# PSUM of an attention stage divided as four banks for the exponentials' scores and three slots for the maxima's scores, instead of three and four

## The chip, the core and the metric

The kernel runs on one core of one Trainium2 chip. A core has five engines with a queue each: TensorE (PE, matrix products; its weight loads are listed apart as PEld), VectorE (DVE), ScalarE (ACT), GpSimd (POOL) and SyncE (SP, which here only starts transfers). They wait for one another through semaphores. TensorE writes its results into PSUM, which has eight banks of 128 partitions x 512 float32 values; a matmul with 512 columns fills one bank, and VectorE or ScalarE reads it from there. The metric is the device time of one execution in microseconds (us); lower is better.

## The reference

The input x has 2 sequences of 2048 tokens with 512 features; cond has one vector of 128 values for each sequence. One transformer layer is computed and its result added to x:

- a conditioned RMS norm: x times 1/rms(x), times a gain and plus a bias that are linear functions of cond
- attention with 16 heads of 32 features: q, k and v are projections of the normed x; for each head softmax(q k^T / sqrt(32)) v over all 2048 keys; then a projection with Wo, and the sum with x
- a second conditioned norm and a SwiGLU block with 2048 hidden features, and again the sum

The reference is in float32; the softmax subtracts the maximum of each row of scores.

## The kernel before

The program has three parts. `project_attend` (lines 47 to 799) first projects eight chunks of 512 tokens to q, k and v, split into a high and a low part, and keeps them in DRAM. Then it runs the attention, which the change touches. `feed` (from line 802) does the output projection and SwiGLU.

**Stages.** The attention has 32 stages (`STAGES`, line 55): 2 sequences x 4 groups of 4 heads x 4 chunks of 512 queries. Stage c computes, for its 512 queries and 4 heads, two kinds of scores:

- The maxima's scores, 64 matmuls of 128 queries x 512 keys (`scores`, lines 686 to 696). VectorE reduces each to one maximum for each query (`reduce`, line 553). Only the maxima are kept.
- The exponentials' scores, 64 matmuls of 128 keys x 512 queries (`scores_T`, lines 678 to 684; 16 blocks of keys times 4 heads). The maximum is already subtracted there, by an additional row of the operand (`rows`). ScalarE takes the exponential into `prob` (line 457); `times_v` multiplies it with v (line 712; 8 matmuls for 2 blocks of keys, 16 records in the trace), and GpSimd adds pairs of exponentials (line 218) and lets a transfer accumulate the sum (line 224), for the denominators.

**The order.** The maxima must be known before the exponentials, so in stage c TensorE interleaves the exponentials' scores of stage c with the maxima's scores of the stage ahead. A stage has eight periods (`PERIODS`). In a period TensorE issues the 16 score matmuls in a list written out by hand (`ORDER`, lines 68 and 69), and then `times_v` for two blocks of keys. Call the maxima's scores of a period m0 to m7, the exponentials' e0 to e7, the reductions r0 to r7, and the periods p0 to p7. The order is

```
m0 e0 m1 e1 e2 m2 e3 m3 m4 m5 e4 e5 m6 e6 m7 e7 | times_v
```

Some periods hold more. At the end of p3 the denominators of the stage before are summed on TensorE into a maxima slot (line 723), and VectorE copies them (line 575) and takes their reciprocal in four pieces, one at the end of each of p4 to p7 (line 581). In p6, after r3, the last maximum of the next stage is there: VectorE negates the maxima (line 559). p7 begins with their transpose into a maxima slot (line 701), which VectorE copies (line 568) and SP sends to the operand (line 341); the next stage begins on TensorE when that transfer has landed (line 733). Stage 30 has maxima's scores only up to the middle of p6, and stage 31 has none.

**PSUM.** In the attention the eight banks are `sT` (3 banks, exponentials' scores), `o_ps` (1, the product with v) and `smax` (4 slots of one bank, maxima's scores, transposes and denominators). Everything written into `smax` is an item with a running number, and item k lies in slot k modulo `MSLOTS`:

```
pe.wait_ge(smax_free, item + 1)
```

`smax_free` starts at `MSLOTS` and grows by one with each reduction or copy, so item k waits until item k - 4 has been read. TensorE takes its instructions in order: a score that waits holds up all that is behind it, exponentials' scores too.

The score of exponential n of a stage (n from 0 to 63) lies in bank n modulo 3 and waits for exponential n - 3 (lines 182 to 188). Since 64 is no multiple of 3, the last one, n = 63, lies in bank 1 and waits for exponential 61.

In the last projected chunk (`last_chunk`, lines 763 to 790) the maxima's scores of stage 0 are mixed in, six to each tile of the projection in three pairs, and go through the same slots.

Of the kernel before, what the change touches and what calls it, by code (L numbers as in the profile page):

```python
# [12 lines left out]
P = 128  # L13
# [3 lines left out]
CH = 512  # L17
# [29 lines left out]
def project_attend(nc, xT, cT, wT, modT, mod_bias, ones_in, ident_in, qk_scr, v_scr, o_scr, mod):  # L47
# [16 lines left out]
    PERIODS = MT // 2  # L64
    PER = MAXES // PERIODS
    EXPS = MT * HG
    MSLOTS = 4
    ORDER = ("max", "exp", "max", "exp", "exp", "max", "exp", "max", "max", "max", "exp", "exp",
             "max", "exp", "max", "exp")
    QUARTER = MT // HG  # L70
# [5 lines left out]
    with ExitStack() as ctx:  # L76
        rig = Rig(nc, ctx, "p2")
# [35 lines left out]
        vbuf.append(rig.sb("vbuf1", [P, MT, P]))  # L113
        o_sb = rig.sb("o_sb", [P, 2, CH])
        den_sb = rig.sb("den_sb", [P, CH])
        sT = rig.ps("sT", [P, 3, CH])
        o_ps = rig.ps("o_ps", [P, CH])
        smax = rig.ps("smax", [P, MSLOTS, CH])

# [33 lines left out]
        exp_done = rig.sem("exp_done")  # L153
# [24 lines left out]
        def den_item(c):  # L178

            return first_item(c) + ((DEN_PERIOD + 1) * PER if left(c) >= 1 else 0)  # L180

        def s_bank(n):

            return 1 if n == EXPS - 1 else n % 3

        def s_before(n):

            return {0: -4, 1: -1, 2: -2, EXPS - 1: EXPS - 3}.get(n, n - 3)

        with nc.Block() as block:  # L190

            @block.gpsimd
            def _(pool):
# [11 lines left out]
                def add_pair(c, j):  # L205
                    pool.wait_ge(exp_done, c * EXPS + 2 * HG * (j + 1))
                    at = 2 * j % TILES
                    if j < 2:

                        if c > 1:  # L210
                            pool.wait_ge(smax_free, den_item(c - 1) + MSLOTS + 1)
                        out = total[:, c % 2, j, :, :]
# [31 lines left out]
            def _(sp):  # L244
# [93 lines left out]
                def send_rows(c, item):  # L338

                    sp.wait_ge(smax_free, item + MSLOTS + 1)  # L340
                    sp.dma_start(qbuf[c % 4][ROWS:AUG, :, :].bitcast(F32)
# [42 lines left out]
            def _(act):  # L384
# [63 lines left out]
                def chunk(c):  # L448
                    for n in range(EXPS):
                        i, h = n // HG, n % HG  # L450
                        act.wait_ge(sT_ready, c * EXPS + n + 1)
                        if h == 0 and not (c == 0 and i < TILES):

                            act.wait_ge(pv_done, c * MT + i - TILES + 1)
                            if i % 2 == 0:
                                act.wait_ge(pair_added, c * PERIODS + (i - TILES) // 2 + 1)
                        act.activation(prob[:, i % TILES, h, :], sT[:, s_bank(n), :], ACT.Exp,  # L457
                                       scale=SCALE).then_inc(exp_done, 1)
                        if n == 2 * HG - 1 and c > 0:
                            evacuate(c - 1)  # L460
# [6 lines left out]
            def _(dve):  # L467
# [88 lines left out]
                def negate(s, item):  # L556

                    dve.wait_ge(smax_free, item + MSLOTS + 1)
                    dve.tensor_reduce(negmax[:, :].bitcast(F32R), part[:, :, :], AX_X, ALU.max,
# [3 lines left out]
                def copy_rows(s, item, slot):  # L563

                    if s > 0:
                        dve.wait_ge(rows_in, s * 16)
                    dve.wait_ge(smax_ready, item + 1)
                    dve.tensor_copy(rows[:, :], smax[0:HG * QT, slot, 0:P])\
                        .then_inc(smax_free, 1)
# [7 lines left out]
                def invert(piece, item):  # L577
                    if piece == 0:
                        dve.wait_ge(smax_free, item + MSLOTS + 1)
                    cols = slice(piece * P, (piece + 1) * P)  # L580
                    dve.reciprocal(den_sb[:, cols], den_sb[:, cols]).then_inc(inverted, 1)

                def chunk(c):
# [3 lines left out]
                    for p in range(PERIODS):  # L587
                        if p == PERIODS - 1 and rest >= 1:
                            copy_rows(c + 1, item + at, (item + at) % MSLOTS)
                            at += 1  # L590
# [39 lines left out]
            def _(pe):  # L630
# [47 lines left out]
                def scores_T(c, n):  # L678

                    i, h = n // HG, n % HG  # L680
                    if not (c == 0 and n < 3):
                        pe.wait_ge(exp_done, c * EXPS + s_before(n) + 1)
                    pe.matmul(sT[:, s_bank(n), :], kbuf[c // CPB % 2][:, h, i * P:(i + 1) * P],  # L683
                              qbuf[c % 4][:, h, :], start=True, stop=True).then_inc(sT_ready, 1)

# [43 lines left out]
                def chunk(c):  # L729
# [6 lines left out]
                    for p in range(PERIODS):  # L736
                        if p == PERIODS - 1 and rest >= 1:
                            transpose_max(c + 1, item + at, (item + at) % MSLOTS)
                            at += 1
                        x, n_s = p * PER, p * 2 * HG  # L740
                        for step in ORDER:
                            if step == "exp":
                                scores_T(c, n_s)
                                n_s += 1
                            else:
                                if x < REST and rest >= 1:
                                    scores(c + 1, EARLY + x, item + at, (item + at) % MSLOTS)
                                    at += 1
                                elif x >= REST and rest >= 2:
                                    scores(c + 2, x - REST, item + at, (item + at) % MSLOTS)  # L750
                                    at += 1
                                x += 1
                        if p == 0 and c > 0:
                            for i in range(MT - 2, MT):
                                times_v(c - 1, i)
                        elif p > 0:
                            for i in range(2 * p - 2, 2 * p):
                                times_v(c, i)
                        if p == DEN_PERIOD and c > 0:
                            denominators(c - 1, item + at, (item + at) % MSLOTS)  # L760
                            at += 1
# [443 lines left out]
def build(nc, xT, cT, wT, modT, mod_bias, woT, w_blocks, ones_in, ident_in, out):  # L1205
    qk_scr = nc.dram_tensor("qk_scr", (2, 2, GROUPS, B, CPB, P, CH), F32).ap()
    v_scr = nc.dram_tensor("v_scr", (B, L // P, P, D), F32).ap()
    o_scr = nc.dram_tensor("o_scr", (GROUPS, B, CPB, P, CH), F32).ap()
    with nc.sbuf_tensor("mod", [P, B, 4, KT], F32) as mod:
        project_attend(nc, xT, cT, wT, modT, mod_bias, ones_in, ident_in, qk_scr, v_scr, o_scr, mod)  # L1210
        feed(nc, xT, woT, w_blocks, ones_in, o_scr, out, mod)
# [43 lines left out]
```

## Time and profile before

| | |
|---|---|
| time, median of 3 runs | 3174.78 us (3173.25 to 3175.18) |
| the profiled execution: its own time | 3174.38 us |
| its span in the trace | 3172.6 us |
| TensorE busy (matmuls) | 3041.2 us, 96% |
| VectorE busy | 2048.4 us, 65% |
| ScalarE busy | 1403.7 us, 44% |
| GpSimd busy | 1607.9 us, 51% |
| DVE line 553, reductions, 2048 | 1248.4 us |
| ACT line 457, exponentials, 2048 | 1060.0 us |
| PE line 694, maxima's scores, 2048 | 756.7 us |
| PE line 683, exponentials' scores, 2048 | 746.3 us |

The span is the time from the first to the last instruction that the profiler recorded; the execution's own time is 1.8 us longer. The shares are means over the whole program. The attention lies between about 332 and 1922 us. Matmuls overlap one another in the trace, since each is shown until its last result is out; the pitch from one start to the next is what a matmul costs TensorE. An idle time in square brackets after an instruction is that of its engine just before it, with what ended it.

### The profile page before, as it was taken

How to read it: one execution, taken by the hardware profiler on the slowest of the kernel's cores; microseconds unless marked ns; L12 is line 12 of the kernel's file. 1: busy time of each engine (PE TensorE's matmuls, PEld its weight loads, DVE VectorE, ACT ScalarE, POOL GpSimd, SP SyncE). 2: the span in 40 equal slices, each digit the busy share in tenths (PEclk: the TensorE clock that was granted, in tenths of full speed). 3: DMA queues.
4: the chain of work that ended last, by engine and by line, in shares of the span. 5: the costliest groups of instructions: out<-in, count | busy, mean ns of one | idle time of the engine just before them, and what ended most of it. 6: DMA issues, size and time to landing. Idle time of an engine off the chain costs nothing. (4 is left out here: it accounts for less than half of the span.)

```text
span 3172.6 us, 39187 instructions
## 1 busy us (share of the span) xinstructions
PE 3041.2 (96%) x14960; PEld 2034.0 (64%) x14960; DVE 2048.4 (65%) x2815; ACT 1403.7 (44%) x2505; POOL 1607.9 (51%) x528
## 2 busy tenths in 40 slices
PE   6999999999999999999999994899999989999999
PEld 5778555555555555555555533688888867888887
DVE  5557888988888888888898833733333365333333
ACT  3221566667666666666666661411111132111111
POOL 2000688888888888888888882221211122211110
PEclk9999999999999999999999997999999999999999
DMA  5474678888888888888887665010010121010001
GB/s 183 175 241 157 144 158 175 168 173 177 164 176 168 173 173 170 173 170 170 175 168 160 140 134 176 14 46 20 20 40 33 47 99 40 20 40 20 20 0 53
DMA packets 123370, 376.98 MB, mean 119 GB/s; under 512 B 11584, under 2 KB 28864, under 8 KB 96464
## 3 DMA queue, kind: packets, MB, share of 16 engines
q0 software_dynamic: 27648, 201.34, 31.7%
q1 hardware_dynamic: 95568, 173.57, 18.8%
q8 instruction: 98, 1.61, 0.2%
q14 instruction: 56, 0.46, 0.0%
HBM read 114.53 MB, written 58.72 MB: 55 GB/s over the span
## 5 line engine op out<-in xcount | busy, mean ns | idle before, releaser
L553 DVE TENSOR_REDUCE p_part<-p_smax 128x1 f32<-128x512 f32 x2048 | 1248.4, 678 | 117.0 <-PE p_smax L694 113.0
L457 ACT ACTIVATE p_prob<-p_sT 128x512 f32<-128x512 f32 x2048 | 1060.0, 604 | 479.9 <-PE p_sT L683 449.5
L218 POOL TENSOR_TENSOR p_pair_sum<-p_prob 128x2048 f32<-128x2048 f32 x192 | 899.9, 4687 | 73.8 <-ACT p_prob L457 42.9
L694 PE MATMUL p_smax<-p_kbuf,p_qbuf 96*128 96x512 f32 x2048 | 756.7, 411 | 8.3 <-DMA p_qbuf<-p_rows 6.2
L683 PE MATMUL p_sT<-p_qbuf,p_kbuf 97*128 97x512 f32 x2048 | 746.3, 405 | 11.5 <-ACT p_prob L457 10.3
L1156 PE MATMUL p_bank<-p_h,p_w_part 128*128 128x512 f32 x3072 | 720.3, 390 | 0.0
L1156 PEld LDWEIGHTS p_bank<-p_h,p_w_part 128*128 128x128 f32 x3072 | 577.0, 188 | 126.0
L694 PEld LDWEIGHTS p_smax<-p_kbuf,p_qbuf 96*128 96x128 f32 x2048 | 387.5, 189 | 280.6 <-DVE p_part L553 157.2
L683 PEld LDWEIGHTS p_sT<-p_qbuf,p_kbuf 97*128 97x128 f32 x2048 | 387.5, 190 | 179.9 <-ACT p_prob L457 123.4
L712 PE MATMUL p_o_ps<-p_prob,p_vbuf 128*32 128x512 f32 x4096 | 493.3, 599 | 0.0
L1074 DVE TENSOR_TENSOR p_act_sb<-p_bank,p_act_sb 128x512 f32<-128x512 f32 x128 | 88.5, 691 | 561.0 <-ACT p_act_sb L985 561.0
L218 POOL TENSOR_TENSOR p_total<-p_prob 128x2048 f32<-128x2048 f32 x64 | 301.6, 4869 | 293.8 <-ACT p_prob L457 293.8
L934 POOL CAST p_w_part<-p_scratch 128x3072 f32 (+1 forms) x16 | 44.1, 2754 | 766.5 <-PE p_bank L1170 702.6
L985 ACT ACTIVATE p_act_sb<-p_bank 128x512 f32<-128x512 f32 x128 | 76.5, 598 | 768.9 <-PE p_bank L1156 768.9
L1170 PE MATMUL p_bank<-p_a,p_w_part 128*128 128x512 f32 x1536 | 384.4, 399 | 10.4 <-DVE p_a L1077 9.7
L1170 PEld LDWEIGHTS p_bank<-p_a,p_w_part 128*128 128x128 f32 x1536 | 289.5, 189 | 84.7 <-issue 12.4
L712 PEld LDWEIGHTS p_o_ps<-p_prob,p_vbuf 128*32 128x32 f32 x4096 | 107.1, 109 | 216.7 <-issue 168.2
L224 POOL DMA_DIRECT2D p_total<-p_pair_sum x192 | 167.7, 873 | 117.0 <-POOL p_pair_sum L218 98.7
L649 PE MATMUL p_tile<-p_h,p_w_part 128*128 128x512 f32 x768 | 185.7, 396 | 14.7 <-DVE p_h L506 14.7
L1077 DVE TENSOR_TENSOR p_a<-p_act_sb,p_a 128x512 fp32r<-128x512 f32 x128 | 122.3, 955 | 99.5 <-ACT p_a L990 99.5
L649 PEld LDWEIGHTS p_tile<-p_h,p_w_part 128*128 128x128 f32 x768 | 145.4, 190 | 48.5 <-issue 18.1
L1028 DVE TENSOR_TENSOR p_y<-p_y,p_bank 128x2048 f32<-128x2048 f32 x64 | 146.4, 2287 | 25.9 <-PE p_bank L1170 25.3
(74 smaller groups left out, 1452.2 us busy)
## 6 DMA issues: line engine op xcount, KB each, us to landing
p_total<-p_pair_sum POOLq DMA_DIRECT2D x192, 1024.0 KB, 7.1
qk_scr<-p_out_qk SPq DMA_DIRECT2D x128, 256.0 KB, 2.6
p_kbuf<-qk_scr SPq DMA_DIRECT2D x96, 256.0 KB, 7.7
p_qbuf<-qk_scr SPq DMA_DIRECT2D x96, 256.0 KB, 7.4
p_scratch<-in_w_blocks SPq DMA_DIRECT2D x16, 1536.0 KB, 6.2
p_xc<-in_xT SPq DMA_DIRECT2D x8, 1024.0 KB, 5.5
v_scr<-p_out_v SPq DMA_DIRECT2D x32, 256.0 KB, 2.0
p_vbuf<-v_scr SPq DMA_DIRECT2D x32, 256.0 KB, 8.5
```

Source lines behind the costliest of these rows:

```text
L218: pool.tensor_tensor(out, prob[:, at, :, :], prob[:, at + 1, :, :], ALU.add).then_inc(pair_added, 1)
L224: pool.dma_start(total[:, c % 2, j % 2, :, :], pair_sum[:, j % 2, :, :], accum_op=ALU.add).then_inc(total_in[j % 2], 16)
L457: act.activation(prob[:, i % TILES, h, :], sT[:, s_bank(n), :], ACT.Exp, scale=SCALE).then_inc(exp_done, 1)
L553: dve.tensor_reduce(part[:, k // KC, k % KC:k % KC + 1], smax[:, slot, :], AX_X, ALU.max).then_inc(smax_free, 1)
L649: mm = pe.matmul(tile[:, bank, :], lhs, rhs, start=(kt == 0 and n == 0), stop=(kt == KT - 1 and n == 2))
L683: pe.matmul(sT[:, s_bank(n), :], kbuf[c // CPB % 2][:, h, i * P:(i + 1) * P], qbuf[c % 4][:, h, :], start=True, stop=True).then_inc(sT_rea ...
L694: pe.matmul(smax[:, slot, :], qbuf[c % 4][0:ROWS, h, q * P:(q + 1) * P], kbuf[c // CPB % 2][0:ROWS, h, kc * CH:(kc + 1) * CH], start=True, ...
L712: mm = pe.matmul(o_ps[cols, :], vbuf[c // CPB % 2][:, i, cols], prob[:, i % TILES, h, :], start=(i == 0), stop=(i == MT - 1))
L1028: dve.tensor_tensor(y[:, ch, :, :], y[:, ch, :, :], bank[:, 4:8, :], ALU.add).then_inc(y_added, 1)
L1077: dve.tensor_tensor(a[:, t % 2, 1, :], act_sb[:, t % 2, :], a[:, t % 2, 0, :].bitcast(F32), ALU.subtract).then_inc(a_ready, 1)
L1156: mm = pe.matmul(bank[:, 2 * (t % 2) + which, :], gate_up(parity, stat, which, kt, ht), h[:, mov, ch, kt, :], start=(n == 0), stop=(n == 3 ...
L1170: mm = pe.matmul(bank[:, 4 + f, :], down(parity, stat, ht, f), a[:, t % 2, mov, :], start=(ht == 0 and n == 0), stop=(ht == HT - 1 and n = ...
```

## The change

One score bank is moved from `smax` to `sT`. Item k of `smax` then waits for item k - 3, and exponential n's score for exponential n - 4. As 64 is a multiple of 4, the special places at the seams of stages go. Nothing else differs; the instructions, their order and their number stay.

```diff
-    MSLOTS = 4
+    MSLOTS = 3
+    SBANKS = 4
...
-        sT = rig.ps("sT", [P, 3, CH])
+        sT = rig.ps("sT", [P, SBANKS, CH])
...
         def s_bank(n):
 
-            return 1 if n == EXPS - 1 else n % 3
-
-        def s_before(n):
-
-            return {0: -4, 1: -1, 2: -2, EXPS - 1: EXPS - 3}.get(n, n - 3)
+            return n % SBANKS
...
-                    if not (c == 0 and n < 3):
-                        pe.wait_ge(exp_done, c * EXPS + s_before(n) + 1)
+                    if not (c == 0 and n < SBANKS):
+                        pe.wait_ge(exp_done, c * EXPS + n - SBANKS + 1)
```

## Rows read from the trace of the kernel before

**Rows 1.** Busy time by window: us, busy (count) by engine, granted clock, DMA share, GB/s

```profile
core 0: us, PE busy (x) PEld busy (x) DVE busy (x) ACT busy (x) POOL busy (x), PEclk, DMA share, GB/s
346.00:1850.00 1504.00, 1490.13 (x8336) 813.01 (x8337) 1317.51 (x2164) 1031.54 (x1988) 1321.38 (x458) 1.00 0.82 167
1850.00:1906.40 56.40, 52.35 (x257) 17.93 (x249) 5.22 (x7) 36.95 (x73) 49.11 (x19) 0.97 0.67 138
```

**Rows 2.** One line of the kernel, L446, once a stage: min/median/max ns, first and last start

```profile
L446 ACT ACTIVATE p_o_sb<-p_o_ps x32: 597/597/599, 385.5 to 1906.5; 128x512 f32<-128x512 f32 x32
```

**Rows 3.** Timeline, matmuls of one ordinary period: start, us, operation, count

```profile
539.40 0.50 PE L694 MATMUL p_smax<-p_kbuf,p_qbuf 96*128 96x512 f32 x1
...
541.15 0.86 PE L694 MATMUL p_smax<-p_kbuf,p_qbuf 96*128 96x512 f32 x3
541.86 0.63 PE L683 MATMUL p_sT<-p_qbuf,p_kbuf 97*128 97x512 f32 x2
...
543.02 0.42 PE L683 MATMUL p_sT<-p_qbuf,p_kbuf 97*128 97x512 f32 x1
543.37 1.92 PE L712 MATMUL p_o_ps<-p_prob,p_vbuf 128*32 128x512 f32 x16
```

**Rows 4.** Timeline, weight loads of the same period

```profile
540.92 0.65 PEld L694 LDWEIGHTS p_smax<-p_kbuf,p_qbuf 96*128 96x128 f32 x3
...
542.56 0.19 PEld L694 LDWEIGHTS p_smax<-p_kbuf,p_qbuf 96*128 96x128 f32 x1
```

**Rows 5.** Reductions: timeline of the same period, and the page's group (mean ns)

```profile
539.93 4.87 DVE L553 TENSOR_REDUCE p_part<-p_smax 128x1 f32<-128x512 f32 x8 [0.94 <-PE p_smax L694]
...
L553 DVE TENSOR_REDUCE p_part<-p_smax 128x1 f32<-128x512 f32 x2048 | 1248.4, 678 | 117.0 <-PE p_smax L694 113.0
```

**Rows 6.** Timeline, matmuls and then weight loads of a period p7

```profile
1505.42 0.28 PE L701 MATMUL p_smax<-p_ident,p_negmax 128*16 128x128 f32 x1
...
1507.97 0.63 PE L683 MATMUL p_sT<-p_qbuf,p_kbuf 97*128 97x512 f32 x2
...
1509.97 1.92 PE L712 MATMUL p_o_ps<-p_prob,p_vbuf 128*32 128x512 f32 x16
1512.34 0.50 PE L694 MATMUL p_smax<-p_kbuf,p_qbuf 96*128 96x512 f32 x1 [0.45 <-DMA p_qbuf<-p_rows]
...
1507.63 0.19 PEld L694 LDWEIGHTS p_smax<-p_kbuf,p_qbuf 96*128 96x128 f32 x1 [0.25 <-DVE p_part L553]
...
1509.54 0.19 PEld L683 LDWEIGHTS p_sT<-p_qbuf,p_kbuf 97*128 97x128 f32 x1 [0.53 <-ACT p_prob L457]
```

**Rows 7.** Timeline, VectorE in p6 and p7 of the same stage

```profile
1500.14 2.48 DVE L553 TENSOR_REDUCE p_part<-p_smax 128x1 f32<-128x512 f32 x4
...
1502.91 2.48 DVE L553 TENSOR_REDUCE p_part<-p_smax 128x1 f32<-128x512 f32 x4
1505.31 0.94 DVE L581 RECIPROCAL p_den_sb<-p_den_sb 128x128 f32<-128x128 f32 x1
1506.17 0.22 DVE L568 COPY p_rows<-p_smax 16x128 f32<-16x128 f32 x1
1506.31 4.85 DVE L553 TENSOR_REDUCE p_part<-p_smax 128x1 f32<-128x512 f32 x8
```

**Rows 8.** Timeline, a period p4: matmuls at its start and end, and reductions

```profile
1487.94 0.50 PE L694 MATMUL p_smax<-p_kbuf,p_qbuf 96*128 96x512 f32 x1
...
1491.95 0.64 PE L712 MATMUL p_o_ps<-p_prob,p_vbuf 128*32 128x512 f32 x4
...
1488.75 4.86 DVE L553 TENSOR_REDUCE p_part<-p_smax 128x1 f32<-128x512 f32 x8
```

**Rows 9.** Timeline, GpSimd's pair sums in stage 31 that waited for ScalarE

```profile
1874.49 4.55 POOL L218 TENSOR_TENSOR p_pair_sum<-p_prob 128x2048 f32<-128x2048 f32 x1 [0.68 <-ACT p_prob L457]
...
1887.08 4.55 POOL L218 TENSOR_TENSOR p_pair_sum<-p_prob 128x2048 f32<-128x2048 f32 x1 [0.52 <-ACT p_prob L457]
```

**Rows 10.** Timeline, one projection tile with six maxima's scores: reductions, and its last pair

```profile
286.61 3.67 DVE L553 TENSOR_REDUCE p_part<-p_smax 128x1 f32<-128x512 f32 x6
...
288.49 0.63 PE L694 MATMUL p_smax<-p_kbuf,p_qbuf 96*128 96x512 f32 x2
```

## The prediction

> **What bounds the kernel now.** I read the windows first. Over 1504 us of attention TensorE has work 99% of the time, VectorE 88%, GpSimd 88%, ScalarE 69%, and the granted clock is 1.00, its 2.4 GHz level [rows 1]. Line 446 runs once a stage, so a stage takes (1906.5 - 385.5)/31 = 49.06 us [rows 2]. Then the timeline: in an ordinary period the 16 scores take from 539.40 to 543.37, 3.97 us, almost without a gap (0.23 us from one score to the next), and the product with v follows at once [rows 3]. So TensorE's own issue is the bound, with no slack to take up a new stall: whatever holds one score holds the rest of the period, and the next period begins when the product with v is through. VectorE is near, but not the bound: it reduces for 4.87 us and had been idle 0.94 us before r0 [rows 5].
>
> All times below count from the start of m0 (539.40). r0 starts at 0.53; a reduction lasts 0.68, and eight in 4.87 us give a pitch of (4.87 - 0.68)/7 = 0.60 [rows 5]. They end at 1.21, 1.81, 2.41, 3.01, 3.61 and so on. The three scores m3, m4, m5 stand together; their loads start at 1.52, 1.75 and 1.98 (0.65 for three, 0.19 each at the end, so 0.23 apart), and m7's at 3.16 [rows 4].
>
> **What a late slot costs.** The trace has such a stall already. In a p7 the transpose takes a slot and the reductions start late; there m5's load came 0.25 us late, at 1507.63, and the following e4 started at 1507.97 [rows 6]. r1, which freed the slot, ended at 1506.31 + 0.60 + 0.67 = 1507.58 [rows 7]. Hence two constants: a load starts 0.05 after the reduction it waits for, and the next matmul starts 0.34 after a late load, not the usual 0.23 behind its neighbour, since nothing was loaded ahead.
>
> **Three slots, ordinary period.** Now mk waits for r(k-3).
> - m3 waits for r0: 1.21 + 0.05 = 1.26, before its load at 1.52. Nothing.
> - m4 waits for r1: load at 1.86 rather than 1.75; the next matmul could start at 2.20, and m5 stands at 2.21 anyway. Nothing.
> - m5 waits for r2: load at 2.46 rather than 1.98; e4 starts at 2.80 instead of 541.86 - 539.40 = 2.46 [rows 3]. +0.34.
> - m6 comes three matmuls later, while r3 ends 0.60 after r2: covered.
> - m7 waits for r4: load at 3.66; by then its own turn is 3.16 + 0.34 = 3.50. e7 starts at 4.00; before at 543.02, that is 3.62 [rows 3]. So the period's delay is 0.38 in all.
>
> The next period's m0 to m2 wait for r5 to r7, whose last ends at 5.41, and the period now lasts 6.2 us: nothing. The reductions never starve either, as m5 is written long before r4 ends. Behind a waiting score in TensorE's queue stand the other scores and the product with v, and behind these ScalarE's exponentials and GpSimd's sums; both come 0.38 later and pay nothing of their own, being busy 69 and 88%. So p0, p1, p2, p3 and p5 each lose 0.38.
>
> **The other periods.**
> - p4: the copy of the denominators goes first; r0 starts at 1488.75 - 1487.94 = 0.81 [rows 8], 0.28 later than in an ordinary period. m5's load waits until 0.81 + 2 x 0.60 + 0.68 + 0.05 = 2.74, e4 follows at 3.08, and from e4 to the product with v it is 543.37 - 541.86 = 1.51 [rows 3]: the product at 4.59 instead of 1491.95 - 1487.94 = 4.01 [rows 8]. +0.58.
> - p6: the negation sits between r3 and r4, and r4 starts at 1502.91 - 1500.14 = 2.77 after r0 instead of 2.40 [rows 7]. m7 waits for r4: 0.54 + 2.77 + 0.68 + 0.05 = 4.04, e7 at 4.38, the product at 4.73 instead of 3.97. +0.76.
> - p7: two gains. Its last score, n = 63, waits today for exponential 61 and loads 0.53 late [rows 6]; in four banks it waits for exponential 59, which is done by then. And the copy of the transposed maxima stands behind a reciprocal that runs until 1506.25 [rows 7]; after a p6 longer by 0.76 that reciprocal is done when p7 begins, so r0 starts at 0.55 instead of 0.89 and the ordinary case holds: product at 0.02 + 4.00 + 0.35 = 4.37 instead of 1509.97 - 1505.42 = 4.55 [rows 6]. -0.18.
>
> A stage: 5 x 0.38 + 0.58 + 0.76 - 0.18 = 3.06 us.
>
> **What the fourth bank gives besides.** In ordinary periods almost nothing: e-scores do not stand in front of TensorE's matmuls now. Small slips of 0.02 it may remove are lost again, since e4 and e7 hang on VectorE's chain, which starts from m0. In stage 31 only exponentials run, and each period could shrink, but GpSimd adds and transfers there without rest: it waited for ScalarE only 0.68 and 0.52 us [rows 9]. So at most -1.2 us; I take that.
>
> **The rest.** The wait for the transfer of the maxima at the start of a stage (0.45 us in this one [rows 6]): p7 is shorter by 0.18, the copy goes out 0.34 earlier, so such waits shrink by 0.16: between 0 and -5 us over 30 stages, I take -2. In the last projected chunk the sixth score of a tile waits for r2: 286.61 + 1.20 + 0.68 + 0.05 = 288.54, load-ready; its matmul stood 0.23 after 288.49, at 288.72 [rows 10], and what follows it could start at 288.88 against 288.95: nothing, and at worst 0.1 in each of 11 tiles. At the seam to stage 0 the reductions run without a pause and TensorE waits one more of them, +0.6 once.
>
> **The sum.** Stages 1 to 29: 29 x 3.06 = 88.7. Stage 0, without denominators: 6 x 0.38 + 0.76 - 0.18 = 2.9. Stage 30, with maxima up to p6: 5 x 0.38 + 0.58 = 2.5. Then -1.2, -2 and +0.6. Together +91.5 us on the profiled execution's own 3174.4 us, which is 0.4 below the median of the runs: 3266 us, 2.9% slower. What is uncertain is the price of a late load. From below: the matmul behind it comes 0.23 after it, not 0.34; e4 then slips 0.24, e7 0.28, and a period costs 0.28 instead of 0.38, a stage 2.2: +66, 3240. From above: m4 and m6, now within 0.05 of their turn, stall too and pay 0.1 each: 0.58 a period, a stage 4.6: +138, 3312. I take the value of the one stall that the trace shows, which is the same instruction at the same place.
>
> **Weighed against the skill.** Rows 6 show the next load only 0.11 after the stalled one. The Trainium skill ("TensorE: Matmul & The Clock Gate", section "Step-by-step: what each phase is for") says that TensorE pulls weight loads ahead of matmuls in flight. By it the load of e4 would be in place while m5 waits, which is the price from below, 3240; the trace speaks for 3266.
>
> **Rivals.**
> 1. *The late load hides (pulled ahead).* As just priced, 3240. For: in ordinary periods loads run ahead of their matmuls. Against: in the p7 e4 did come 0.34 after the late load [rows 6].
> 2. *The clock falls.* With a stall in each period TensorE might be granted 1.2 GHz at times. In the last stages, where it waits in every period, the mean is 0.97 over 56.4 us [rows 1], so (1 - 0.97) x 2 x 56.4 = 3.4 us at the low level. One such drop a stage would cost half of it, 1.7 x 30 = 51 us: 3317. Against: that stretch has longer waits than 0.4 us and fell once in a stage and more. The Trainium skill ("TensorE: Matmul & The Clock Gate", section "A second HAM failure mode: psum-queue depth-cycling") describes this oscillation for a kernel that cycles through PSUM banks; the rows before the change show none, 1.00 over 1504 us.
> 3. *Three slots are enough, and the kernel gets faster.* VectorE is idle 0.94 a period, so on the mean it keeps up. If m5's slot were free at its turn, p7 would save its 0.4 and the end 1.2: 30 x 0.4 + 1.2 = 13 us, 3161. It decides at one point: r2 must have ended by 1.98, and by rows 4 and 5 it ends at 2.41. For it: only the mean load.
> 4. *The gain and the loss cancel,* or the slot is not what TensorE waits for: 3175. Nothing speaks for it.
>
> **How the numbers follow.** Forecast, 3266: 0.76. Rival 1: 0.10; rival 2: 0.08; rival 3: 0.04; rival 4: 0.02. The range 3232 to 3304 takes in the price from below and most of that from above, and leaves out the clock rival and the two without loss. What differs by under 0.2% (6 us) can't be told from no change here. Faster 0.04, same 0.02, slower 0.94.
>
> **What would show it.** In the changed kernel m5's load waits for VectorE in nearly every period, and about 0.4 us stand between m4 and m5 or behind m5; p6 shows a second one before m7; an ordinary period lasts 6.2 instead of 5.82 us, a stage about 52.1; n = 63 no longer waits for ScalarE; VectorE's idle time before r0 grows to 1.3 us. Wrong would be: periods of 5.82 us; stalls on another instruction; a granted clock below 1.00 in the attention.

## The result, and the profile after

The changed kernel takes 3256.82 us (median of 5 runs, 3255.16 to 3257.11), the kernel before 3175.18 us beside it (median of 5): a ratio of 1.0254, 95% interval 1.024 to 1.0268. It is slower, by 2.5%; the forecast was 3266 us, 2.9%. The profiled executions took 3257.11 and 3174.38 us, so what follows accounts for 82.7 us.

The attention's first 1600 us, as busy time by window of the changed kernel (columns as in [rows 1]):

```profile
338.00:1938.00 1600.00, 1570.03 (x8392) 803.24 (x8391) 1330.61 (x2172) 1038.87 (x2002) 1328.41 (x462) 1.00 0.78 158
```

The clock is 1.00 as before, VectorE has gone from 88 to 83% and GpSimd from 88 to 83%: the same work is spread over a longer time. TensorE still reads as 98% busy, because a matmul is shown as busy until its last result is out (a score for some 0.40 us, at a pitch of 0.23); the new stalls have to be looked for in its weight loads. The view of waits, restricted to them (us in total, times, longest us), has them on top:

```profile
PEld p_smax L691 <- DVE p_part L550: 332.2, 851, 1.6
```

Before, the maxima's loads waited 157 us for VectorE in 277 places. Not all of such waits cost TensorE time: the first load behind a product with v is shown with one although the scores start on time. An ordinary period of the changed kernel, its matmuls and then its weight loads (lines are three lower than before: 691 is the old 694, 680 the old 683, 709 the old 712, 550 the old 553):

```profile
644.88 0.51 PE L691 MATMUL p_smax<-p_kbuf,p_qbuf 96*128 96x512 f32 x1
...
646.63 1.23 PE L691 MATMUL p_smax<-p_kbuf,p_qbuf 96*128 96x512 f32 x3
647.70 0.63 PE L680 MATMUL p_sT<-p_qbuf,p_kbuf 97*128 97x512 f32 x2
...
648.90 0.39 PE L680 MATMUL p_sT<-p_qbuf,p_kbuf 97*128 97x512 f32 x1
649.22 0.64 PE L709 MATMUL p_o_ps<-p_prob,p_vbuf 128*32 128x512 f32 x4
```

```profile
646.77 0.19 PEld L691 LDWEIGHTS p_smax<-p_kbuf,p_qbuf 96*128 96x128 f32 x1 [0.17 <-DVE p_part L550]
647.36 0.19 PEld L691 LDWEIGHTS p_smax<-p_kbuf,p_qbuf 96*128 96x128 f32 x1 [0.41 <-DVE p_part L550]
647.47 0.42 PEld L680 LDWEIGHTS p_sT<-p_qbuf,p_kbuf 97*128 97x128 f32 x2
...
648.56 0.19 PEld L691 LDWEIGHTS p_smax<-p_kbuf,p_qbuf 96*128 96x128 f32 x1 [0.20 <-DVE p_part L550]
```

Read beside [rows 3] and [rows 4]: the three maxima m3 to m5 took 0.86 us and take 1.23. The loads of m4, m5 and m7 wait for reductions, m5's longest, until 2.48 us after m0 (forecast 2.46). e4 starts at 2.82 (2.80), e7 at 4.02 (4.00), the product with v at 4.34 (4.35; before 3.97). VectorE shows the other side, in its timeline of the same period and the next: it had waited 0.95 us for r0, and now 1.3.

```profile
645.43 4.87 DVE L550 TENSOR_REDUCE p_part<-p_smax 128x1 f32<-128x512 f32 x8 [1.34 <-PE p_smax L691]
651.61 0.69 DVE L550 TENSOR_REDUCE p_part<-p_smax 128x1 f32<-128x512 f32 x1 [1.31 <-PE p_smax L691]
```

The eight reductions take 4.87 us as in [rows 5]: VectorE does the same work at the same pace, and only the order in which TensorE may write into its slots is tighter.

Here is where the time went. For stages 1 to 29 I took from both traces the time from the first score of each period to its product with v; the means over 29 stages, and for p7 the product with v too:

| us | before | after | change | forecast |
|---|---|---|---|---|
| scores, p0, p1, p3, p5 | 3.97 | 4.34 | +0.37 | +0.38 |
| scores, p2 | 4.03 | 4.33 | +0.30 | +0.38 |
| scores, p4 | 4.02 | 4.61 | +0.60 | +0.58 |
| scores, p6 | 3.97 | 4.71 | +0.74 | +0.76 |
| scores, p7 | 4.54 | 4.37 | -0.17 | -0.18 |
| product with v, p7 (waits for the maxima's transfer behind it) | 2.10 | 1.90 | -0.20 | -0.07 |

In p6 the load of m7 has the second stall, 0.58 us, and at the end of p7 the load of the last score, n = 63, no longer waits for ScalarE (weight loads of the changed kernel, a p6 and the p7 behind it):

```profile
681.87 0.19 PEld L691 LDWEIGHTS p_smax<-p_kbuf,p_qbuf 96*128 96x128 f32 x1 [0.58 <-DVE p_part L550]
...
688.21 0.19 PEld L680 LDWEIGHTS p_sT<-p_qbuf,p_kbuf 97*128 97x128 f32 x1
```

The sum is 79.4 us over these 29 stages. Stage 0 with the last projected chunk, and stages 30 and 31, add 5.7. The part ahead of the attention is 3.9 us shorter and the part behind it 1.6 longer, which is not the change's: the first maxima's score starts between 273.1 and 278.5 us in the kernels below, without any order in it. 79.4 + 5.7 - 3.9 + 1.6 = 82.8.

### The profile page after: what moved, and what is told of

Its sections match the earlier page's. It is cut to its first block and busy times, and to the rows that moved or that the text cites. A ratio compares the mean times of both kernels' runs of the same rounds, so it can differ in the third digit from the quotient of the medians.

```text
span 3255.3 us, 39187 instructions
## 1 busy us (share of the span) xinstructions
PE 3113.6 (96%) x14960; PEld 2021.0 (62%) x14960; DVE 2052.7 (63%) x2815; ACT 1403.4 (43%) x2505; POOL 1606.6 (49%) x528
## 5 line engine op out<-in xcount | busy, mean ns | idle before, releaser
L215 POOL TENSOR_TENSOR p_pair_sum<-p_prob 128x2048 f32<-128x2048 f32 x192 | 881.5, 4591 | 150.3 <-ACT p_prob L454 125.3
L691 PE MATMUL p_smax<-p_kbuf,p_qbuf 96*128 96x512 f32 x2048 | 840.0, 430 | 29.9 <-DVE p_part L550 2.3
L680 PE MATMUL p_sT<-p_qbuf,p_kbuf 97*128 97x512 f32 x2048 | 732.7, 400 | 3.0 <-DMA p_qbuf<-p_rows 2.2
```

Source lines behind the costliest of these rows:

```text
L215: pool.tensor_tensor(out, prob[:, at, :, :], prob[:, at + 1, :, :], ALU.add).then_inc(pair_added, 1)
L691: pe.matmul(smax[:, slot, :], qbuf[c % 4][0:ROWS, h, q * P:(q + 1) * P], kbuf[c // CPB % 2][0:ROWS, h, kc * CH:(kc + 1) * CH], start=True, ...
```

## The experiments

Times are medians; the ratio is to the kernel before, run beside it. The same line of code has a number that differs by up to four from kernel to kernel. In the code cuts, `...` stands for lines left out.

**Three slots, with three banks.** The rest of the change undone:

```diff
-    MSLOTS = 4
+    MSLOTS = 3
```

> The kernel before with three maxima slots and nothing else: the exponentials keep three banks, one PSUM bank stays unused. Theory (the missing slot costs, the fourth bank pays a little back in p7): ordinary periods have 4.34 us of scores as in the changed kernel, p4 4.60, p6 4.71; p7 keeps the wait of its last score for exponential 61 and has about 4.8 us instead of 4.37; some 30 x 0.45 = 13 us above the changed kernel, 3270 us. Rival (the fourth bank is worth nothing): 3257. Rival (the place of the tiles in PSUM costs, not the number of slots): 3175.

Measured: 3273.23 us, ratio 1.0303 (1.0286 to 1.032). The periods p0 to p6 are those of the changed kernel within 0.01 us in the mean (4.34, p4 4.62, p6 4.72); p7 has 4.86 instead of 4.37. 29 x 0.48 = 14 us, of the 16 by which the times differ. So the missing slot makes the whole loss, and the fourth bank pays part of it back, at one place. The weight loads at the end of such a p7, with the wait of the last score for exponential 61:

```profile
638.12 0.19 PEld L694 LDWEIGHTS p_smax<-p_kbuf,p_qbuf 96*128 96x128 f32 x1 [0.20 <-DVE p_part L553]
638.83 0.19 PEld L683 LDWEIGHTS p_sT<-p_qbuf,p_kbuf 97*128 97x128 f32 x1 [0.53 <-ACT p_prob L457]
```

**Two slots.** The suspected cost once more:

```diff
-    MSLOTS = 3
+    MSLOTS = 2
```

> The changed kernel with two maxima slots instead of three (seven banks used): the suspected cost once more. Theory, worked out as for three slots with mk waiting for r(k-2): an ordinary period 4.96 to 5.05 us of scores (+1.0 on before), p4 5.24, p6 5.33, p7 4.99; a stage 8.3 us over before, about 3415 us. Rival (each slot taken away costs the same 0.37 a period): 3340. Rival (the clock falls with more stalls): granted clock below 1.00 in the attention and over 3450.

Measured: 3458.76 us, ratio 1.0885 (1.0863 to 1.0906). The second slot costs more than the first, 202 us after 82, as "mk waits for r(k - slots)" says and a fixed price for each slot does not. It was 44 us dearer than worked out. Half of that lies in stages 1 to 29, where an ordinary period has 5.11 us of scores, not 5.0; the other half in the last projected chunk, stage 0 and stage 30 (8, 9 and 6 us longer than before), which the sum of 29 or 30 stages had left out. For the periods I had let the reductions run without a gap. The trace shows that with two slots they don't:

```profile
640.13 5.15 DVE L550 TENSOR_REDUCE p_part<-p_smax 128x1 f32<-128x512 f32 x8 [1.79 <-PE p_smax L691]
```

Eight reductions take 5.15 us instead of 4.87; now VectorE waits for a score that waited for VectorE. The window 340 to 2150 us has these stalls in each period and a granted clock of 1.00, so the clock rival is out, for this density of stalls and for the change's lesser one:

```profile
340.00:2150.00 1810.00, 1728.02 (x8446) 775.86 (x8450) 1405.78 (x2180) 1057.34 (x2026) 1336.94 (x465) 1.00 0.69 142
```

**Three slots, maxima spread.** Is it the slot, or the three maxima in a row that meet it?

```diff
-    ORDER = ("max", "exp", "max", "exp", "exp", "max", "exp", "max", "max", "max", "exp", "exp",
-             "max", "exp", "max", "exp")
+    ORDER = ("max", "max", "max", "exp", "exp", "exp", "max", "exp", "exp", "max", "exp", "exp",
+             "max", "exp", "max", "max")
```

> The changed kernel (three slots, four banks) with another ORDER: m0 m1 m2 e0 e1 e2 m3 e3 e4 m4 e5 e6 m5 e7 m6 m7, so that m3 to m7 come at about the pace of the reductions. Theory (it is the three maxima in a row that meet the missing slot, not the slot by itself): only m7 waits, an ordinary period has 4.09 us of scores, p4 4.37, p6 4.47, p7 4.12; about 3204 us. Rival (VectorE's reductions are slower with three slots, whatever the order): 3257. Rival (exponentials that start later cost as much): over 3257.

Measured: 3249.23 us, ratio 1.0227 (1.021 to 1.0244): a miss by 45 us. An ordinary period has 4.25 us. The weight loads say why; those that wait are no longer the maxima's but the exponentials', one ScalarE pitch of 0.49 us apart:

```profile
604.70 0.19 PEld L680 LDWEIGHTS p_sT<-p_qbuf,p_kbuf 97*128 97x128 f32 x1 [0.20 <-ACT p_prob L454]
...
605.19 0.19 PEld L680 LDWEIGHTS p_sT<-p_qbuf,p_kbuf 97*128 97x128 f32 x1 [0.19 <-ACT p_prob L454]
...
605.68 0.19 PEld L680 LDWEIGHTS p_sT<-p_qbuf,p_kbuf 97*128 97x128 f32 x1 [0.30 <-ACT p_prob L454]
```

With e0 in the fourth place instead of the second ScalarE begins two places later (e0 starts 0.80 us after m0 here, 0.35 in the changed kernel), and then e4 to e7 wait for its banks, four of them or not. The order had moved the stall from one reader of PSUM to the other. That the late e0 is the reason is a guess until an order puts e0 back and spreads the maxima all the same:

**Three slots, alternating.**

```diff
-    ORDER = ("max", "exp", "max", "exp", "exp", "max", "exp", "max", "max", "max", "exp", "exp",
-             "max", "exp", "max", "exp")
+    ORDER = ("max", "exp", "max", "exp", "max", "exp", "max", "exp", "exp", "max", "exp", "exp",
+             "max", "exp", "max", "max")
```

> The changed kernel (three slots, four banks) with a third ORDER: m0 e0 m1 e1 m2 e2 m3 e3 e4 m4 e5 e6 m5 e7 m6 m7. As in the spread order m3 to m7 come at the pace of the reductions, but e0 comes second again, so that no score waits for ScalarE. Theory (the loss is where the three maxima in a row meet the missing slot; the spread order lost its gain to exponentials that began three places late): only m7 waits, an ordinary period has about 4.09 us of scores (4.34 in the changed kernel, 4.25 in the spread order), p6 4.47, p7 4.12; about 3205 us. Rival (with three slots VectorE's chain costs about 0.3 a period in any order): 3245 to 3257.

Measured: 3201.05 us, ratio 1.0086 (1.0071 to 1.0102). An ordinary period has 4.10 us (4.09 expected), p6 4.48, p7 4.14. The weight loads of a period, from m4 on: only the last, m7's, waits.

```profile
730.88 0.19 PEld L691 LDWEIGHTS p_smax<-p_kbuf,p_qbuf 96*128 96x128 f32 x1
731.11 0.42 PEld L680 LDWEIGHTS p_sT<-p_qbuf,p_kbuf 97*128 97x128 f32 x2
731.58 0.19 PEld L691 LDWEIGHTS p_smax<-p_kbuf,p_qbuf 96*128 96x128 f32 x1
731.81 0.19 PEld L680 LDWEIGHTS p_sT<-p_qbuf,p_kbuf 97*128 97x128 f32 x1
732.05 0.19 PEld L691 LDWEIGHTS p_smax<-p_kbuf,p_qbuf 96*128 96x128 f32 x1
732.57 0.19 PEld L691 LDWEIGHTS p_smax<-p_kbuf,p_qbuf 96*128 96x128 f32 x1 [0.33 <-DVE p_part L550]
```

So 56 of the 82 us hang on the order, with the same slots, banks and reductions; what remains is m7, which no place in the list is late enough for, and the periods p4 and p6, where VectorE does something besides.

**Four slots, without the seam.** If the fourth bank pays 14 us in p7, can the kernel before have them without it? The banks rotate on over the stages (`s_bank` is given c too, here and where ScalarE reads):

```diff
-            return 1 if n == EXPS - 1 else n % 3
+            return (c * EXPS + n) % 3
...
-                        pe.wait_ge(exp_done, c * EXPS + s_before(n) + 1)
+                        pe.wait_ge(exp_done, c * EXPS + n - 3 + 1)
```

> The kernel before with four slots and three banks, but the banks rotate on over the seam of stages (bank (64 c + n) modulo 3), so that the last exponentials' score of a stage waits for exponential 60 instead of 61. Theory: p7 has 4.15 us of scores instead of 4.54; what is saved is partly taken by the wait for the transfer of the maxima behind p7, whose landing does not move (its product with v then lasts 2.3 to 2.5 us instead of 2.10 in the mean); 3168 to 3173. Rival (the seam is worth its whole 0.4 us a stage): 3163. Rival (nothing): 3175.

Measured: 3176.46 us, ratio 1.0 (0.999 to 1.0009). p7 did fall, from 4.54 to 4.07 us of scores, but its product with v grew from 2.10 to 2.61: 13.8 us saved in 29 stages and 14.7 lost right behind. In the profiled execution another 6 us went to three stages: p0 of stages 10 and 16 took 5.50 us instead of 3.97, right after the two longest of these waits (product with v 3.46 and 3.48 us instead of 1.85) and with a granted clock of 0.83 in the 10 us around each, and p1 of stage 1 took 6.73, at 0.83 too. The matmuls at the start of the next stage, and the transfer it waited for (the line with its landing times, in us, is from the view of one line):

```profile
669.60 1.92 PE L708 MATMUL p_o_ps<-p_prob,p_vbuf 128*32 128x512 f32 x16
672.12 0.50 PE L690 MATMUL p_smax<-p_kbuf,p_qbuf 96*128 96x512 f32 x1 [0.60 <-DMA p_qbuf<-p_rows]
```

```profile
DMA to landing us min/median/max: 1.8/5.6/6.5
```

The transfer of 8 KB with the transposed maxima takes 5.6 us in the median, and 1.8 at the least. The seam's 0.4 us lay beside that transfer and cost nothing: counted from the start of p7, in the mean of stages 1 to 29, the transfer lands at 6.52 us in the kernel before and at 6.63 here, and the next stage starts at 6.65 and 6.68. In the changed kernel it lands at 5.48, the next stage starts at 6.28, and so the seam's wait would be on the path: there it is worth 14 us. Of that earlier landing 0.30 us come from the issue, since three slots have made p6 longer and VectorE's copy goes out earlier in p7. The rest is a shorter transfer, 4.8 us from issue to landing instead of 5.5, and no run here shows why.

**Early denominators, and early rows.** Two attempts to send that transfer earlier in the kernel without the seam. First the denominators at the end of p2 and no reciprocal in front of the copy:

```diff
-    DEN_PERIOD = 3
+    DEN_PERIOD = 2
+    PIECES = (3, 4, 5, 7)
...
-                        if p >= DEN_PERIOD + 1 and c > 0:
-                            invert(p - DEN_PERIOD - 1, den_at)
+                        if p in PIECES and c > 0:
+                            invert(PIECES.index(p), den_at)
```

> The kernel of four slots without the seam, and in it the denominators one period earlier (end of p2), with the four reciprocal pieces at the end of p3, p4, p5 and p7, so that none stands before the copy of the transposed maxima in p7. Theory (behind p7 it is the landing of the maxima's transfer that sets the start of the next stage): the copy goes out 0.4 us earlier, the product with v in p7 falls from 2.61 to about 2.2 in the mean, and the time by 30 x 0.35 to about 3166 us. Rival (the wait is for something else, the queue of transfers): 3176.

Measured: 3189.94 us, ratio 1.0049 (1.0035 to 1.0062), and 13 us above the kernel without the seam. The transfer was issued 0.30 us earlier in p7 and landed at the same place, 6.62 us after its start: from issue to landing it took 6.0 us in the median instead of 5.6. The product with v in p7 grew to 2.81, and p2 lost 7 us in 29 stages; ScalarE's waits for GpSimd are 27.5 us in the attention (6.7 without this edit). That the landing follows other traffic and not its own issue fits, but which traffic I have not isolated; the pair sums' transfers of 1 MB, which take 7.2 us, are the large ones at that time.

Then also the transpose at the end of p6, behind the list instead of ahead of p7's (and the copy after r7 likewise):

```diff
-                        if p == PERIODS - 1 and rest >= 1:
-                            transpose_max(c + 1, item + at, (item + at) % MSLOTS)
-                            at += 1
...
+                        if p == PERIODS - 2 and rest >= 1:
+                            transpose_max(c + 1, item + at, (item + at) % MSLOTS)
+                            at += 1
                         if p == 0 and c > 0:
```

> As the kernel with the early denominators, and the transpose of the maxima is issued at the end of p6's scores instead of the start of p7, its copy after r7 of p6. Theory: the transfer goes out some 0.8 us earlier than in the kernel of four slots without the seam, and hardly waits any more: p7's product with v 1.9 to 2.0 us; about 3157 us, under both kernels. Rival (the landing follows the queue, not the issue): 3166 to 3176.

Measured: 3179.41 us, ratio 1.0014 (1.0005 to 1.0023). p7's product fell to 2.08; p7 as a whole saved 18 us in 29 stages over the kernel without the seam. But p2 grew by 0.37 (11 us; ScalarE's waits for GpSimd are 44.5 us here), and p6 by 0.38 (11 us): the transpose takes a slot behind m4 to m7 and waits until r4, which stands behind the negation, has freed it. Its load, from the timeline of weight loads:

```profile
761.71 0.19 PEld L680 LDWEIGHTS p_sT<-p_qbuf,p_kbuf 97*128 97x128 f32 x1 [0.19 <-ACT p_prob L454]
762.29 0.09 PEld L698 LDWEIGHTS p_smax<-p_ident,p_negmax 128*16 128x16 f32 x1 [0.39 <-issue]
```

The rule that makes the change slow, item k behind the reader of an item a few before (here k - 4), took back 11 of the 18 us. That the wait was for r4 is by the code and the times, as the row names no engine: in 30 of the 32 transposes the load starts 0.12 us after r4 has ended.

**Maxima one period earlier.** The transfer gets a whole period more:

```diff
-    EARLY = 12
+    EARLY = 20
...
-            pairs = (PERIODS - 1) * PER if left(c) >= 2 else REST
+            pairs = (PERIODS - 2) * PER if left(c) >= 2 else REST
...
-                        if p == PERIODS - 1 and rest >= 1:
+                        if p == PERIODS - 2 and rest >= 1:
```

(the last one at the transpose and at its copy), without the seam and with it:

> The kernel of four slots and three banks without the seam, and the maxima of a stage finished one period earlier: 20 instead of 12 of its 64 reductions are made a stage further ahead, so the negation comes in p5 and the transpose at the start of p6; its transfer has a whole period more to land. Theory (what the seam saves was taken by the landing of that transfer, which follows the queue of transfers and not its issue): p7 has 3.97 us of scores and its product with v 1.85 (before 4.54 and 2.10), p6 4.07 (3.97); 29 x 0.72 = 21 us less than before, about 3154 us, under both kernels. Rival (the wait moves on to another transfer, the keys or queries of the next stage, which are now needed earlier): 3165 to 3175.

> The kernel before (four slots, three banks, with the seam) and the maxima finished one period earlier in the same way. Theory: the seam's wait now stands alone: p7 has 4.4 us of scores, its product with v 1.85; some 29 x 0.4 = 12 us over the same kernel without the seam, about 3166 us. Rival (the seam is worth nothing anyway): the same time as without it.

Measured: 3205.04 us, ratio 1.0097 (1.008 to 1.0114), without the seam, and 3203.44, ratio 1.0088 (1.0071 to 1.0105), with it. At p7 all is as expected: 3.97 us of scores without the seam, 4.46 with it, and 1.85 for the product in both. The seam alone is worth 29 x 0.49 = 14 us there, and neither total shows it, since the time comes back elsewhere. In both kernels p3 waits for keys (0.76 and 0.79 us a stage in the mean, in single stages several us, with a granted clock of 0.84 in the 22 us around one of them). And p2 waits for ScalarE, which waits for GpSimd: p2 has 4.48 us of scores without the seam and 4.13 with it, which takes 10 of the 14 us. The waits of the kernel without the seam for keys and for GpSimd in the attention, 340 to 1850 us:

```profile
PE p_smax L690 <- DMA p_kbuf<-qk_scr: 15.0, 7, 2.9
...
ACT p_prob L453 <- POOL p_total L214: 44.9, 19, 2.9
```

In the kernel before, the second of these is 9.9 us, in 5 places. A last run loaded the keys earlier:

```diff
-                        load_k(c // CPB + 1, c % CPB)
+                        for h in ((0, 1), (2,), (3,), ())[c % CPB]:
+                            load_k(c // CPB + 1, h)
```

> The kernel with early maxima and without the seam, and each head's keys of the next group loaded up to one stage earlier (heads 0 and 1 in the first stage of a group, 2 in the second, 3 in the third). Theory: the waits for keys in p3 and the clock they cost go (27 us over stages 1 to 29 in the kernel with early maxima alone), which leaves the saving in p7; GpSimd's sums, which take nearly a whole stage, keep part of it in p2; 3165 to 3176 us, at best a little under the kernel before. Rival (GpSimd keeps all of it): 3175 to 3185.

Measured: 3182.63 us, ratio 1.0022 (1.0012 to 1.0031). The waits for keys are gone, and those for GpSimd have grown again, in the same view:

```profile
ACT p_prob L454 <- POOL p_total L214: 58.7, 22, 3.1
```

p2's scores alone grew by 24 us in 29 stages against the kernel before, as much as p7 saved. In the kernel before GpSimd waits for ScalarE, once its sums have begun, only 41.7 us in the 1510 us of that view, about 1.4 us in a stage of 49. So it fits that GpSimd stands right behind TensorE as a bound and takes what TensorE saves; no run with less work on GpSimd shows it. None of these kernels is faster than the kernel before.

## Why the prediction was right, and where it was off

- *TensorE's issue is the bound and passes a stall on.* So it was: each period is longer by what its scores are.
- *The constants.* A load 0.05 us behind its reduction and the next matmul 0.34 behind a late load came from one stall of one p7 [rows 6, 7]. They hold in the changed kernel: m5's load at 647.36, e4 at 647.70, and in all 232 periods of stages 1 to 29 the load stands 0.05 us behind the end of a reduction and e4 0.33 to 0.35 behind the load. With them every period came out within 0.02 us, save p2.
- *p2.* Its 4.03 us before is a mean with a few stages up to 4.72, which I had not looked at; the longer periods took these away, 2 us in all. With the ordinary price 0.01 too high, the periods' term was 85.1 us for 29 stages instead of 88.7.
- *The wait for the maxima's transfer.* I put it at -2 us, because p7 becomes a little shorter and the copy goes out a little earlier. It fell by 5.8. The earlier copy was right (0.36 us against a forecast of 0.34), but I had read one stage's wait [rows 6] and taken an unchanged time from issue to landing for granted; its median went from 5.4 to 4.5 us, for a cause that stays open. This is the term that was mis-sized most, 4 of the 9 us by which the forecast was too high, and 0.8 us outside the bounds I gave it (0 to -5).
- *Stage 31.* The gain there was to be 1.2 us at most, because GpSimd sets the end. Its periods p2 to p6 did get 0.49 us shorter (3.57 to 3.09), and the wait behind the last product with v grew from 15.8 to 19.0 us: the stage became 0.6 us longer. That GpSimd sets the end was right, the 1.2 us were not there. Stage 30 cost 1.6 instead of 2.5 us; its p6 and p7, with few or no maxima's scores, got 0.5 and 1.0 us shorter for the same reason as stage 31's periods, which the forecast had not counted, and the wait for the maxima's transfer behind them 1.2 longer. Together +2.2 us (forecast +1.3).
- *The rest* of the difference, 2.3 us, lies outside the attention.
- *Rivals.* The late load does not hide: e4 stands 0.33 to 0.35 behind it, never 0.23. The rule of the Trainium skill ("TensorE: Matmul & The Clock Gate", section "Step-by-step: what each phase is for"), that weight loads are pulled ahead of matmuls in flight, holds here as long as nothing waits: the load behind a waiting load starts 0.11 us after it, at 647.47 behind 647.36, not before. The clock rival is out by the windows of the changed kernel up to 1938 us and of the one with two slots. In the last stage the granted clock is 0.82 (1938 to 2003 us; before, 0.89 from 1857.55 to 1922), so the sign named for being wrong, a clock below 1.00 in the attention, shows there alone, where GpSimd sets the end. The oscillation that the Trainium skill describes on the same page ("A second HAM failure mode: psum-queue depth-cycling") does not appear in the window up to 1938 us, nor with two slots (1.00 in both). That three slots are enough on the mean is true of VectorE (83% busy) and does not decide, as the alternating order shows: with the same three slots and the same reductions it loses 26 us instead of 82.

## What to carry to other kernels

Count a ring of PSUM slots against the longest burst of its writer, not against the mean load of its reader: write down when each reduction ends, and compare with the turn of the score that reuses its slot; an order that matches the reader's pace was worth 56 us here with no more memory. Where a change takes a slot from one reader to give it to another, ask which of the two has a writer waiting at its bank now, and whether that wait is on the path at all: the seam's 0.4 us a stage was in plain sight in the trace and lay beside a transfer. When a second engine is nearly as busy as the first, as GpSimd here at 88%, look at where its waits go before counting a saving on the first: p2 took back here what p7 gave.

## What was not expected of the hardware

A transfer of 8 KB landed 1.8 us after its issue at the least and, from kernel to kernel, 3.6 to 6.1 us in the median of the 32 stages, and an earlier issue did not always make it land earlier (issued 0.30 us earlier in p7 it landed at 6.62 us instead of 6.63). The granted clock stayed at 1.00 over 1810 us in which TensorE was stalled for about a fifth of each period's scores (5.11 us instead of 3.97), in short waits spread over the period; in the kernel without the seam two single waits of 1.6 us were each followed by a p0 that took 5.50 us instead of 3.97, with a granted clock of 0.83 in the 10 us around.
